# Assembling triangular inverses from 64x64 blocks, in a layer of gated delta attention and a spline feed-forward

### What does this kernel compute?

```python
xn = layernorm(x)
q, k, v = short_conv(xn @ Wq), short_conv(xn @ Wk), short_conv(xn @ Wv)   # 6 heads; 64, 64 and 128 wide
beta, g = sigmoid(xn @ Wb), -exp(A_log) * softplus(xn @ Wa + dt_bias)
def _step(S, xs):                       # gated delta rule, token by token, S is 64x128 for each head
    qt, kt, vt, gt, bt = xs
    S = S * exp(gt)
    delta = (vt - kt @ S) * bt
    S = S + outer(kt, delta)
    return S, qt @ S
o = rmsnorm(scan(_step, S0, ...)) * norm_weight * silu(xn @ Wg)
out = x + o @ Wo + ffn(xn)              # ffn: down(silu(gate(xn)) * up(xn)), weights are cubic splines
```

### What does the change do?

- X: instead of one product of 128x128 for each head, two of 64x64 on the two diagonal quarters, into one bank for all six heads instead of two banks. The eviction is one instruction of 128x384 instead of two, into a smaller `Xs` that lies in `eg`.
- Y: reads 64 rows instead of 128. Z: two products of 64x64 for each head instead of one of 128x128; VectorE writes the negated blocks into `W` with two instructions on 32 partitions each instead of subtracting in place with two on 128.
- X2: only the lower 64 rows of the output, so a stationary block of 64 columns instead of 128. Its products and those of Z2 are issued alternately, head by head; Z2's operands now lie in rows 64 to 127, and its result is written negated.
- GpSimd no longer clears `W` in stages 1 to 3.
- The loops over stages 1 to 3 on all five engines are written out, with constants in the place of registers.

```diff
     for k in range(NCH + 3):
         if k < NCH:
-            order += [(2, ("X", k, 0)), (3, ("X", k, 1))]
+            order += [(2 + k % 2, ("X", k))]
         if 0 <= k - 1 < NCH:
-            order += [(4, ("Y", k - 1)), (5, ("Z", k - 1, 0)), (6, ("Z", k - 1, 1))]
+            order += [(4, ("Y", k - 1)), (5, ("Z", k - 1))]
         if 0 <= k - 2 < NCH:
             order += [(7, ("X2", k - 2))]
         if 0 <= k - 3 < NCH:
-            order += [(4, ("Z2", k - 3))]
+            order += [(6, ("Z2", k - 3))]
...
+        Xs = eg[:].rearrange("p a h c -> p (a h c)")[:, 0:NH * CH].rearrange("p (a h k) -> p a h k", a=2, h=NH)
...
+        TOP, BOTTOM = slice(0, 64), slice(64, 128)
...
# TensorE
-                        for hf in range(2):
-                            ps, f = claim(("X", k, hf), s)
-                            for h in range(3):
-                                i = ch(k, 2 * h + hf)
-                                ins = nc.tensor.matmul(ps[:, 128 * h:128 * h + 128], BA[:, 0, i, :], Tbd[:, i, :], start=True, stop=True)
-                            ins.then_inc(f, 1)
+                        ps, f = claim(("X", k), s)
+                        for h in range(NH):
+                            for rows in (TOP, BOTTOM):
+                                ins = nc.tensor.matmul(ps[rows, 64 * h:64 * h + 64], BA[rows, 0, ch(k, h), rows],
+                                                       Tbd[rows, ch(k, h), rows], start=True, stop=True)
+                        ins.then_inc(f, 1)
...
-                            ins = nc.tensor.matmul(ps[0:64, 64 * h:64 * h + 64], W[:, ch(c, h), 0:64],
-                                                   eg[:, c % 2, h, 0:64], start=True, stop=True)
+                            ins = nc.tensor.matmul(ps[TOP, 64 * h:64 * h + 64], W[TOP, ch(c, h), TOP],
+                                                   Xs[TOP, c % 2, h, :], start=True, stop=True)
                         ins.then_inc(f, 1)
-                        for hf in range(2):
-                            ps, f = claim(("Z", c, hf), s)
-                            for h in range(3):
-                                i = 2 * h + hf
-                                ins = nc.tensor.matmul(ps[:, 128 * h:128 * h + 128], eg[:, c % 2, i, :], W[:, ch(c, i), :], start=True, stop=True)
-                            ins.then_inc(f, 1)
-                    c = k - 2
+                        ps, f = claim(("Z", c), s)
+                        for h in range(NH):
+                            for rows in (TOP, BOTTOM):
+                                ins = nc.tensor.matmul(ps[rows, 64 * h:64 * h + 64], Xs[rows, c % 2, h, :],
+                                                       W[rows, ch(c, h), rows], start=True, stop=True)
+                        ins.then_inc(f, 1)
+                    c, c2 = k - 2, k - 3
                     if 0 <= c < NCH:
...
                         ps, f = claim(("X2", c), s)
                         ready(pe, ("Y", c), s)
-                        for h in range(NH):
-                            ins = nc.tensor.matmul(ps[:, 64 * h:64 * h + 64], BA[0:64, 0, ch(c, h), :],
+                    if 0 <= c2 < NCH:
+                        ps2, f2 = claim(("Z2", c2), s)
+                        ready(pe, ("X2", c2), s)
+                        ready(pe, ("Z", c2), s)
+                    for h in range(NH):
+                        if 0 <= c < NCH:
+                            ins = nc.tensor.matmul(ps[BOTTOM, 64 * h:64 * h + 64], BA[TOP, 0, ch(c, h), BOTTOM],
                                                    T1[:, c % 2, h, :], start=True, stop=True)
...
+                        if 0 <= c2 < NCH:
+                            ins = nc.tensor.matmul(ps2[TOP, 64 * h:64 * h + 64], X2s[BOTTOM, c2 % 2, h, :],
+                                                   W[BOTTOM, ch(c2, h), BOTTOM], start=True, stop=True)
...
# the loop, the same on VectorE, ScalarE, GpSimd and the DMA queue's engine
-            with pe.Fori(0, nst - 1) as r:
-                s, b = At(r, 1), At(r, 0)
+            for r in range(nst - 1):
+                s, b = At(None, r + 1), At(None, r)
...
# VectorE
-                        for hf in range(2):
-                            filled(dve, ("X", k, hf), s)
-                            ps, d = out_of(("X", k, hf))
-                            v.tensor_tensor(eg[:, k % 2, hf:NH:2, :], heads3(ps),
-                                            P.level32[:].unsqueeze(1).broadcast_to([128, 3, CH]), ALU.mult).then_inc(d, 1)
+                        filled(dve, ("X", k), s)
+                        ps, d = out_of(("X", k))
+                        v.tensor_tensor(Xs[:, k % 2, :, :], heads64(ps, slice(0, 128)),
+                                        P.level32[:].unsqueeze(1).broadcast_to([128, NH, 64]), ALU.mult).then_inc(d, 1)
...
-                        for hf in range(2):
-                            filled(dve, ("Z", c, hf), s)
-                            ps, d = out_of(("Z", c, hf))
-                            ws = W[:, NH * c + hf:NH * c + NH:2, :]
-                            v.tensor_tensor(ws, ws, heads3(ps), ALU.subtract).then_inc(d, 1)
+                        filled(dve, ("Z", c), s)
+                        ps, d = out_of(("Z", c))
+                        for r in (0, 64):
+                            ins = v.tensor_scalar(W[r:r + SUB, mine, r + SUB:r + 2 * SUB],
+                                                  heads64(ps, slice(r, r + SUB))[:, :, SUB:], -1.0, None, ALU.mult)
+                        ins.then_inc(d, 1)
...
# GpSimd
-                g_.memset(W[:], 0.0)
```

More of the change, by code:

```diff
@@ L423, in constants @@
         for b in (1, 3):
-            made(g.memset(P.level32[SUB * b:SUB * b + SUB, SUB * (b - 1):SUB * b], 1.0))
+            made(g.memset(P.level32[SUB * b:SUB * b + SUB, 0:SUB], 1.0))
         made(g.memset(P.pair[:], 0.0))
@@ L665, in solve @@
                         ps, f = claim(("Y", c), s)
-                        for hf in range(2):
-                            ready(pe, ("X", c, hf), s)
+                        ready(pe, ("X", c), s)
                         for h in range(NH):
-                            ins = nc.tensor.matmul(ps[0:64, 64 * h:64 * h + 64], W[:, ch(c, h), 0:64],
-                                                   eg[:, c % 2, h, 0:64], start=True, stop=True)
+                            ins = nc.tensor.matmul(ps[TOP, 64 * h:64 * h + 64], W[TOP, ch(c, h), TOP],
+                                                   Xs[TOP, c % 2, h, :], start=True, stop=True)
                         ins.then_inc(f, 1)
-                        for hf in range(2):
-                            ps, f = claim(("Z", c, hf), s)
-                            for h in range(3):
-                                i = 2 * h + hf
-                                ins = nc.tensor.matmul(ps[:, 128 * h:128 * h + 128], eg[:, c % 2, i, :], W[:, ch(c, i), :], start=True, stop=True)
-                            ins.then_inc(f, 1)
-                    c = k - 2
+                        ps, f = claim(("Z", c), s)
[5 more added lines that the diff above has]
+                    c, c2 = k - 2, k - 3
                     if 0 <= c < NCH:
@@ L683, in solve @@
                         ready(pe, ("Y", c), s)
-                        for h in range(NH):
-                            ins = nc.tensor.matmul(ps[:, 64 * h:64 * h + 64], BA[0:64, 0, ch(c, h), :],
-                                                   T1[:, c % 2, h, :], start=True, stop=True)
[L687 to L691, removed]
-                        for hf in range(2):
[L693 to L697, removed]
+                    if 0 <= c2 < NCH:
[5 more added lines that the diff above has]
+                            ins = nc.tensor.matmul(ps[BOTTOM, 64 * h:64 * h + 64], BA[TOP, 0, ch(c, h), BOTTOM],
+                                                   T1[:, c % 2, h, :], start=True, stop=True)
+                            if h == NH - 1:
+                                ins.then_inc(f, 1)
+                        if 0 <= c2 < NCH:
+                            ins = nc.tensor.matmul(ps2[TOP, 64 * h:64 * h + 64], X2s[BOTTOM, c2 % 2, h, :],
+                                                   W[BOTTOM, ch(c2, h), BOTTOM], start=True, stop=True)
+                            if h == NH - 1:
+                                ins.then_inc(f2, 1)
             def state_product(s, c, name, which, hf):
@@ L999, in heads3, with heads64 @@
                 return ps[:, 0:HALF].rearrange("p (h d) -> p h d", h=3)
-            def heads64(ps, lo_):
-                return ps[lo_:lo_ + 64, 0:64 * NH].rearrange("p (h d) -> p h d", h=NH)
+            def heads64(ps, rows):
+                return ps[rows, 0:64 * NH].rearrange("p (h d) -> p h d", h=NH)
             def solve(s):
@@ L1007, in solve @@
                     if k < NCH:
-                        for hf in range(2):
-                            filled(dve, ("X", k, hf), s)
```

(42 more changed lines are left out.)

### What does the profiler show before the change?

One profiled execution on the slowest core, in us unless ns is written; L12 is line 12 of the kernel. 1 busy time (PEld: TensorE's weight loads), 2 busy tenths in 40 slices (PEclk: granted clock), 3 DMA queues, 4 the chain that ended last, 5 costly groups with the idle time before them and its releaser, 6 DMA issues. The chain is left out here.

```text
span 1099.0 us, 16672 instructions
## 1 busy us (share of the span) xinstructions
PE 950.9 (87%) x5592; PEld 567.2 (52%) x5592; DVE 649.5 (59%) x1463; ACT 456.0 (41%) x1038; POOL 339.1 (31%) x351
## 2 busy tenths in 40 slices
PE   3886499989789989898989988947699999999888
PEld 2452387655477645387646477612244444444333
DVE  5789546586646585745675834528985083191430
ACT  3645325444613453723544724425584072170420
POOL 2468401265701245801145720138451000000000
PEclk9899689989998998997998989967789999999999
DMA  7331400101410201230201030152273101101101
GB/s 211 113 73 39 96 1 20 68 1 30 78 51 3 87 1 29 47 80 4 78 10 17 25 77 1 40 157 80 74 229 113 46 20 58 58 0 38 38 20 39
DMA packets 70561, 61.78 MB, mean 56 GB/s; under 512 B 48059, under 2 KB 52028, under 8 KB 70470
## 3 DMA queue, kind: packets, MB, share of 16 engines
q1 hardware_dynamic: 62526, 41.42, 13.6%
q0 software_dynamic: 4224, 13.37, 3.9%
q10 hardware_dynamic: 3720, 5.85, 1.6%
HBM read 38.08 MB, written 23.13 MB: 56 GB/s over the span
## 5 line engine op out<-in xcount | busy, mean ns | idle before, releaser
L1834 PE MATMUL pd<-dw,it 128*128 128x512 f16 x256 | 97.8, 382 | 1.5 <-DVE it L2035 1.5
L2040 DVE SCALAR_TENSOR_TENSOR yr<-pd,yr 128x512 f32<-128x512 f32 x16 | 11.1, 692 | 148.1 <-PE pd L1836 148.1
L1924 ACT ACTIVATE sg<-pg 128x512 f32<-128x512 f32 x64 | 37.7, 590 | 146.7 <-PE pg L1825 146.7
L1835 PE MATMUL pd<-dw,it 128*128 128x512 f16 x256 | 97.8, 382 | 0.0
L1836 PE MATMUL pd<-dw,it 128*128 128x512 f16 x256 | 97.6, 381 | 0.0
L1734 POOL DMA_DIRECT2D yr<-y_attn x16 | 8.7, 544 | 241.0 <-DMA out<-yr 241.0
L557 PE MATMUL bank<-x_hi,w_hi 128*128 128x512 f16 x192 | 74.7, 389 | 2.7 <-DVE x_lo L864 1.5
L557 PE MATMUL bank<-x_lo,w_hi 128*128 128x512 f16 x192 | 74.3, 387 | 0.0
L557 PE MATMUL bank<-x_hi,w_lo 128*128 128x512 f16 x192 | 74.0, 386 | 0.0
L1405 POOL TENSOR_TENSOR rn<-t,mhalf 128x6 f32<-128x6 f32 x16 | 22.7, 1417 | 136.2 <-DVE t L1065 136.1
L557 PE MATMUL bank<-w_hi,x_hi 128*128 128x384 f16 x128 | 43.5, 340 | 23.9 <-ACT gate L1206 15.3
(11 more groups left out here) (250 smaller groups left out, 2374.8 us busy)
## 6 DMA issues: line engine op xcount, KB each, us to landing
xb<-in_x SPq DMA_DIRECT2D x4, 1024.0 KB, 6.0
xr<-in_x SPq DMA_DIRECT2D x16, 256.0 KB, 2.7
y_attn<-xr SPq DMA_DIRECT2D x16, 256.0 KB, 2.0
down_rows<-dn SPq DMA_DIRECT2D x4, 1024.0 KB, 8.1
yr<-y_attn POOLq DMA_DIRECT2D x16, 256.0 KB, 2.9
out<-yr SPq DMA_DIRECT2D x16, 256.0 KB, 2.0
xn_hi<-x_hi POOLq DMA_DIRECT2D x4, 512.0 KB, 3.1
xn_lo<-x_lo POOLq DMA_DIRECT2D x4, 512.0 KB, 4.5
```

The lines of the kernel that those rows point to most:

```text
L1834: nc.tensor.matmul(ps[:], it_hi[:, i, tok], dw[:, i, 0, :], start=i == 0, stop=False)
L1835: nc.tensor.matmul(ps[:], it_hi[:, i, tok], dw[:, i, 1, :], start=False, stop=False)
```

### How fast was the old version?

| what | value |
|---|---|
| median of three runs | 1100.2 us |
| the profiled execution: time, span | 1100.49 us, 1099.0 us |
| granted TensorE clock, mean | 0.925 |
| busy: TensorE, VectorE, ScalarE, GpSimd | 950.9, 649.5, 456.0, 339.1 us |
| busy from 328 to 500 us (a stage): TensorE, VectorE, ScalarE, GpSimd | 152.8, 107.2, 75.5, 63.6 us |
| GpSimd's memset of `W`, one of three | 2.66 us |

### What was expected?

TensorE was taken to bound the assembly of the inverses; savings of 10 + 5 + 3 + 5.5 + 2 less 4 us of waits gave 21.5 us, from 1100.2 to about 1079 us, range 1062 to 1091 in 8 of 10 cases.

### Did it help?

The edit saved 4.7% of the run time.

The changed kernel took 1046.7 us (median of ten runs, 1043.3 to 1051.7) against 1100.2 us: a ratio of 0.9527, 95% interval 0.95 to 0.9554, 53 us less. The forecast was 1079 us with a range of 1062 to 1091.

What follows compares the result with a forecast made beforehand.

Steps and rivals of the forecast that it cites:

- What bounds the stretch: Assembly of the inverses: TensorE's groups follow without a gap, VectorE and ScalarE wait, so TensorE time saved is time saved.
- X2 at half the width, 0.64 us a chunk: X2's stationary block goes from 128 to 64 columns: 1.55 to 0.91 us, sixteen times, 10 us saved.
- X and Z, 0.3 us a chunk together: X and Z as 24 half-width passes, partly overlapping, at some 1.3 us: 0.3 us a chunk back, 5 us in all.
- The lower end, 1062 us: Whole kernel's time if quarters overlap fully, with 24 passes in 0.9 us; also the low end of the range.
- X2 beside Z2, 3 us: X2 and Z2 overlapping in the assembly: another 0.2 to 0.3 us in each of twelve chunks, 3 us saved.
- The loop, 5.5 + 2 us: Written-out loop: TensorE's 5.5 us standing at two jumps goes, plus perhaps 2 us of slow first products behind them.
- The new waits between short groups, 4 us: Near each stage's end the shared X2 and Z2 group waits for ScalarE's copy: about 1 us four times, 4 us lost.
- The way to slower, a falling clock: New waits lower TensorE's clock in half of each solve: about 5 us per stage added, savings eaten, near 1112 us.

### Why the time fell by 53 us where 21 were forecast

The main cause is that TensorE runs neighbouring 64x64 products in different quarters of its array at the same time. In the changed kernel 24 passes of 64x64 in turns take 0.91 us, as long as twelve without a partner. With the same products issued quarter by quarter 24 passes took 2.45 us where they take 1.55 us in turns at the same lower clock, and that kernel took 1122.0 us, though only some 23 us of that, by an estimate from stretches at equal clock, are the order's own up to the last Y of each solve, and much of the rest goes with a granted clock of 0.50 through all four assemblies. A second cause, a third of the gain, is the written-out loop: alone it brought 1098.8 to 1080.6 us.

- **What bounds the stretch: right.** TensorE's chain of products was said to bound the assembly, with VectorE's evictions off the path. With VectorE's work cut to the same 8.9 us but the products quarter by quarter, the solve (the assembly of one stage's inverses) took 36.7 us instead of 17.4 to 19.4, with TensorE busy for 35.3 of them; so it isn't the evictions.
- **X2 at half the width, 0.64 us a chunk: right in kind and a little low.** X2 went from 1.48 to 0.67 us from start to start, 0.8 us a chunk; sixteen times that is 13 us instead of 10.
- **X and Z, 0.3 us a chunk together: this is the step that failed first.** The prediction had read overlap from the state product, whose outputs alternate between two halves and whose twelve passes with 128 moving columns took 0.88 us, and put 24 passes with 64 moving columns at 1.3 us. No row gave that figure, and even by it X and Z (1.50 and 1.60 us before) would have given back 0.5 us, 8 us in sixteen chunks and not 5. Measured are 0.91 us for 24 passes: the overlap is full. The twelve passes of 128 moving columns fit this, with twice the columns in each, but no run changed the moving columns alone. From start to start X fell by 0.70 us and Z by 0.88, 1.6 us a chunk and 25 us in sixteen chunks where the forecast had 5. The Trainium skill, page "TensorEngine Tiling (Array Packing)", section "Key Properties", says that "Different tiles can execute LdWeights and Matmul in parallel". The trace agrees: 24 passes in 0.91 us.
- **The lower end, 1062 us, was too high by its own terms.** With 24 passes in 0.9 us X and Z give 0.65 us each a chunk, 21 us; with the forecast's 10 us for X2, 0.7 us for Z2 beside X2 in twelve chunks, 7.5 us for the loop and 4 us of waits, 43 us come out, 1057 us. The range should have reached at least that far, since the overlap's size was the open question.
- **X2 beside Z2, 3 us: too low, by the same step.** Where both are in one turn of the pipeline, X2 and Z2 took 2.32 us from start to start before and take 0.85 us head by head in turns; X2 alone takes 0.67. So Z2 costs 0.18 instead of 0.84 us, 8 us less in twelve chunks. Not all of that hangs on the turns: with X2 and Z2 issued one behind the other the kernel took 1050.4 us, 3.7 us more in the median and at the edge of the scatter.
- **The loop, 5.5 + 2 us: the second step that failed.** The prediction took the gain as TensorE's own idle time at two jumps and slow products behind them. All five loops written out gained 18 us. Of these 5.5 us are the jumps, 5.7 us lie between a stage's scores and its solve, 3.4 us in the solves, the rest is scattered. With TensorE's loop alone written out the kernel gained 6.5 us. In that run's trace VectorE's jumps came to light, 2.5 us on issue each with TensorE waiting 1.9 and 2.9 us for it, which before lay inside VectorE's wait for TensorE; and 4.0 of the 5.7 us ahead of the solves were already gained. With the loop written out on the DMA-issuing engine alone nothing was gained (1097.8 us). So most of what quickens the stretch ahead of the solve goes with TensorE's program; by what mechanism stays open. The Trainium skill, page "Runtime: NRT & Kernel Launch", section "Instruction fetch mechanics", says that a taken branch whose target lies outside the instructions already fetched stalls the engine until they are fetched. The traces agree as far as they go: 3.4 and 2.1 us on TensorE at the two jumps, none in the straight code.
- **The new waits between short groups, 4 us: right in size, with another releaser.** A solve now waits 1.0 and 0.65 us at its tail where it waited 0.6 to 0.8 us before. The trace names VectorE's eviction of the Z2 before, from the one bank that Z2 now has, and not ScalarE's copy; the copy ended 0.3 and 0.1 us ahead of it, so it alone would have cost nearly as much.
- **The way to slower, a falling clock: not in this kernel.** Behind the new 0.65 us wait the twelve passes took 0.91 us in all four solves, at full clock. Nor did such a wait always go with a lower one in the kernel before: the twelve passes behind it took 1.49, 0.88, 1.51 and 0.88 us in its four solves. Over a whole solve the clock of the changed kernel was 0.84 to 0.86 in three and 1.00 in one, against 0.90 to 0.94 before; where it was low, it was so in the first 5 to 6 us of the solve and not behind the new waits. With the products quarter by quarter it was 0.50 in every solve and the kernel took 1122 us. The forecast had 1112 us for this way, from another cause, and its sum needs the savings of all the blocks to be gone as well: 20 us on top of 1079 would be 1099.
- **Not all of the solves' gain arrived.** From the kernel with only the loops written out to the changed one the solves shortened by 40.6 us (115.7 to 75.1) and the span by 34.9. From a solve to the next stage's scores the former took 78.8, 78.5 and 77.8 us at clocks of 0.95, 0.93 and 0.95, the changed kernel 80.0, 78.6 and 79.8 us at 0.91, 0.93 and 0.91: where the clock is lower the stretch is longer, 3.3 us in sum. Another 2.4 us lie behind the last solve. Why the clock is lower there no run shows.

### What carries over to other kernels?

Where products are 64 wide or less, cut to the blocks that aren't zero, put neighbours in the instruction stream into different quarters (other output half at least), and count a pair at the price of one: here twelve wide passes became 24 narrow ones and took half the time. That was seen with 32-bit operands and 64 moving columns. When the same products are issued one quarter after the other, they can be slower than the full-size ones, as here with 1122.0 against 1098.8 us, at a clock of 0.50 in the solves. Before pricing a loop from one engine's idle time at its jumps, look at what the other engines do at the same place: their jumps hide in waits for the first. And in any comparison of two product orders read the granted clock of the stretch first.

### What did the runs show of the hardware that was not expected?

- Overlap does not need different input rows: with both products on rows 0 to 63 and outputs in different halves, 24 passes took 1.55 us at the lower clock, the same as on two diagonal quarters; one quarter after the other took 2.45 us.
- The order and place of small products moved the granted clock while their number stayed: over a solve with the same 353 recorded passes it was 0.84 to 1.00 in turns on two diagonal quarters, 0.61 with X and Z from the upper rows alone, 0.50 quarter by quarter.
- A product of another group can start among the last ones of the group ahead if it lies in another quarter: single passes of Y, Z and X2 are mixed in the timeline though they are issued in order.
- In stages 1 to 3 four DMAs took 3.1 to 3.3 us to issue in the kernel before and 2.1 us in the kernels whose TensorE program was written out, whatever the program of the engine that issues them. In stage 0, written out in every kernel, they took 2.3 to 3.0 us.
